# A gathered float32 table stored as three bfloat16 parts, and its one-hot matmuls as three bfloat16 products

## The edit

The third table holds, for each node, 3 x 256 bfloat16 values in place of 256 float32: `hi` is the product rounded to bfloat16 (ScalarE, from PSUM), `rest` the product less `hi` (VectorE, from PSUM), `mid` is `rest` rounded (ScalarE), and `lo` is `rest` less `mid` (GpSimd). They are staged in 24 buffers and stored tile by tile. A gathered row has 1536 bytes in place of 1024. The one-hot matrices of the third pass are written as bfloat16, and each visit is three bfloat16 matmuls that accumulate in PSUM. As the ring of 16 buffers is larger, four of them lie in a region that is in use before the pass, so 12 gathers in place of 16 are issued early.

```diff
@@ -159,7 +159,8 @@
         gtmp = gates[:, T * NE:2 * T * NE]
         gsml = sb("gsml", [P, 2 * T])
         ps = [ctx.enter_context(nc.psum_tensor(f"ps{b}", [P, 512], F32)) for b in range(8)]
-        table = [dram(f"table{n}", [T * P, D]) for n in range(3)]
+        table = [dram(f"table{n}", [T * P, D]) for n in range(2)]
+        table3 = dram("table3", [T * P, 3 * D], BF16)
         src_pad, dst_pad = dram("src_pad", [CHR, P], I32), dram("dst_pad", [CHR, P], I32)
         at_dram = dram("at_dram", [CHR], I32)
         h_sorted = dram("h_sorted", [ZERO + P, HID])
@@ -1515,7 +1516,11 @@
         gw = U[:, 3084:3092].rearrange("p (c n) -> p c n", c=2)
         gbr, lower = U[:, 3092:3096], U[:, 3096:3112]
         bend, spread = U[0:NG + 1, 3328:3584], U[0:NG + 1, 3584:3840]
-        hot = [U[:, 3840 + 512 * q:3840 + 512 * (q + 1)] for q in range(4)]
+        hot = [U[:, 3840 + 256 * q:3840 + 256 * (q + 1)].bitcast(BF16) for q in range(4)]
+        EARLY = 12
+        row3 = ([rows[:, u * 384:(u + 1) * 384].bitcast(BF16) for u in range(10)] +
+                [U[:, 4864 + u * 384:5248 + u * 384].bitcast(BF16) for u in range(2)] +
+                [work[:, u * 384:(u + 1) * 384].bitcast(BF16) for u in range(4)])
         gws = U[:, 5888:6912].rearrange("p (c n) -> p c n", c=2)
         c_row, W2 = U[:, 6912:7424], U[:, 7424:7936]
         m_row, m_xT, m_h, m_hT = (U[:, 7936 + q * D:7936 + (q + 1) * D] for q in range(4))
@@ -1533,14 +1538,20 @@
         yg = [rows[:, b * D:(b + 1) * D] for b in range(YG)]
         x3 = [rows[:, YG * D + b * (D + 1):YG * D + (b + 1) * (D + 1)] for b in range(4)]
         xT3 = [small[:, b * D:(b + 1) * D] for b in range(2)]
+        NST = 24
+        stage = [ACC[:, b * 384:(b + 1) * 384].bitcast(BF16) for b in range(NST)]
+        rest = [small[:, 2 * D + b * D:2 * D + (b + 1) * D] for b in range(2)] + [work[:, 512 + b * D:512 + (b + 1) * D] for b in range(2)]
         s_fw = sem("f_weights")
         N_FW = 3 + 3 * NG + NG + 5 + 3
         with nc.Block() as block:
-            xt, mm, tb = steps("h_", "xt mm tb")
+            xt, mm = steps("h_", "xt mm")
+            rs, lw = (Step(sem("h_" + n), 4) for n in "rest low".split())
+            hi_, md = sem("h_high"), sem("h_mid")
+            s_tabs = [sem(f"h_tab{b}") for b in range(8)]
             row, gr, tp = (Step(sem("h_" + n), 4) for n in "row gr tp".split())
             ya = Step(sem("h_ya"), YG)
             s_yg = [sem(f"h_yg{b}") for b in range(YG)]
-            s_w, s_sl, s_n, s_nf, s_one, s_tab, s_bs, s_k = (sem("h_" + n) for n in "w sl n nf one tab bs k".split())
+            s_w, s_sl, s_n, s_nf, s_one, s_bs, s_k = (sem("h_" + n) for n in "w sl n nf one bs k".split())
 
             @block.sync
             def _(sp):
@@ -1568,7 +1579,13 @@
                 sp.wait_ge(s_k, 4)
                 for e in range(NG):
                     ld(ew2[:, e, 64 * (e % 2):64 * (e % 2) + 64], A["L1_ffn_eW2"][e])
-                to_table(sp, 2, tb, s_tab)
+                for t in range(T):
+                    sp.wait_ge(*lw.after(t))
+                    if t >= 8:
+                        sp.wait_ge(s_tabs[t % 8], 16 * (t // 8))
+                    sp.dma_start(table3[t * P:(t + 1) * P, :], stage[t % NST]).then_inc(s_tabs[t % 8], 16)
+                for b in range(8):
+                    sp.wait_ge(s_tabs[b], 16 * ((T - 1 - b) // 8 + 1))
                 sp.wait_ge(s_fw, N_FW * 16)
 
             @block.gpsimd
@@ -1579,10 +1596,21 @@
                 g.memset(f_w[:, NG:NG + 1], 1.0).then_inc(s_k, 1)
                 for b in range(4):
                     g.memset(x3[b][:, D:D + 1], 1.0).then_inc(s_one, 1)
+                LOWLAG = 21
+                g.sem_inc(lw.sem, lw.depth)
+
+                def low(t):
+                    mid, lo = stage[t % NST][:, D:2 * D], stage[t % NST][:, 2 * D:3 * D]
+                    g.wait_ge(md, t + 1)
+                    g.tensor_tensor(lo, rest[t % 4], mid, ALU.subtract).then_inc(lw.sem, 1)
                 for t in range(T):
                     g.wait_ge(*ya.room(t))
                     g.indirect_dma_start(out=yg[t % YG], out_offset=None, in_=y_sorted,
                                          in_offset=bass.IndirectOffsetOnAxis(ap=pos_all[:, t:t + 1], axis=0)).then_inc(s_yg[t % YG], 16)
+                    if t >= LOWLAG:
+                        low(t - LOWLAG)
+                for t in range(T - LOWLAG, T):
+                    low(t)
                 g.wait_ge(s_w, 3 * 16)
                 g.tensor_tensor(b_row, b_row, b_row2, ALU.add).then_inc(s_bs, 1)
                 g.wait_ge(s_k, 4)
@@ -1596,20 +1624,30 @@
 
             @block.scalar
             def _(a):
-                start(a, row, tb)
-
-                def a_tb(t):
+                start(a, row)
+
+                def a_hi(t):
                     a.wait_ge(*mm.after(t))
-                    a.copy(ACC[:, t * D:(t + 1) * D], ps[2 + t % 2][:, 0:D]).then_inc(tb.sem, 1)
+                    if t >= NST:
+                        a.wait_ge(s_tabs[t % 8], 16 * ((t - NST) // 8 + 1))
+                    a.copy(stage[t % NST][:, 0:D], ps[2 + t % 2][:, 0:D]).then_inc(hi_, 1)
+
+                def a_mid(t):
+                    a.wait_ge(*rs.after(t))
+                    a.copy(stage[t % NST][:, D:2 * D], rest[t % 4]).then_inc(md, 1)
                 for t in range(T):
                     a.wait_ge(s_nf, t // HG + 1)
                     a.wait_ge(*gr.room(t))
                     a.activation(x3[t % 4][:, 0:D], XN[:, t * D:(t + 1) * D], ACT.Identity, bias=nmr[:, t:t + 1],
                                  scale=rstd[:, t:t + 1]).then_inc(row.sem, 1)
                     if t >= 2:
-                        a_tb(t - 2)
-                for t in (T - 2, T - 1):
-                    a_tb(t)
+                        a_hi(t - 2)
+                    if t >= 5:
+                        a_mid(t - 5)
+                for t in range(T, T + 5):
+                    if t - 2 < T:
+                        a_hi(t - 2)
+                    a_mid(t - 5)
 
             @block.tensor
             def _(pe):
@@ -1619,7 +1657,7 @@
 
                 def p_mm(t):
                     pe.wait_ge(*xt.after(t))
-                    pe.wait_ge(*tb.room(t))
+                    pe.wait_ge(*rs.room(t - 2 + rs.depth))
                     pe.matmul(ps[2 + t % 2][:, 0:D], xT3[t % 2][:, 0:P], wn[:, 0, :], start=True, stop=False)
                     pe.matmul(ps[2 + t % 2][:, 0:D], xT3[t % 2][:, P:D], wn[:, 1, :], start=False, stop=True).then_inc(mm.sem, 1)
                 for t in range(T):
@@ -1639,17 +1677,24 @@
 
             @block.vector
             def _(v):
-                start(v, xt, ya)
+                start(v, xt, ya, rs)
                 link = Chain(v, s_n)
 
                 def v_st(t):
                     v.wait_ge(*ya.after(t))
                     v.bn_stats(mv[:, t, :], XN[:, t * D:(t + 1) * D]).then_inc(s_sl, 1)
+
+                def v_rest(t):
+                    v.wait_ge(hi_, t + 1)
+                    v.wait_ge(*lw.room(t))
+                    v.tensor_tensor(rest[t % 4], ps[2 + t % 2][:, 0:D], stage[t % NST][:, 0:D], ALU.subtract).then_inc(rs.sem, 1)
 
                 def v_xt(t):
                     v.wait_ge(*tp.after(t))
                     v.wait_ge(*mm.room(t))
                     v.tensor_copy(xT3[t % 2], ps[t % 2][:, 0:D]).then_inc(xt.sem, 1)
+                    if t >= 2:
+                        v_rest(t - 2)
                 for g in range(T // HG + 1):
                     late = iter(range(max(0, HG * g - HG), HG * g))
                     for t in range(HG * g, HG * g + HG):
@@ -1678,6 +1723,8 @@
                                     v_xt(u)
                         group_factors(v, spread, c, newton[:, T:2 * T][:, c], newton[:, 0:T][:, c])
                         v.sem_inc(s_nf, 1)
+                for t in (T - 2, T - 1):
+                    v_rest(t)
 
 
         s_gr = [sem(f"j_g{u}") for u in range(RING // 2)]
@@ -1685,7 +1732,7 @@
 
         def gather3(g, x):
             u = x % RING
-            g.indirect_dma_start(out=rows[:, u * D:(u + 1) * D], out_offset=None, in_=table[2],
+            g.indirect_dma_start(out=row3[u], out_offset=None, in_=table3,
                                  in_offset=bass.IndirectOffsetOnAxis(ap=src_idx[:, x:x + 1], axis=0)).then_inc(s_gr[u // 2], 16)
 
         wqkv = ACC[:, 0:1536].rearrange("p (c n) -> p c n", c=2)
@@ -1727,7 +1774,7 @@
             def _(g):
                 g.memset(ACC[:, 3072:3328], 0.0).then_inc(s_z3, 1)
                 g.memset(nval, float(N)).then_inc(s_z3, 1)
-                for x in range(RING):
+                for x in range(EARLY):
                     gather3(g, x)
                 g.memset(ACC[:, ATMP:T * D], 0.0).then_inc(s_z3, 1)
 
@@ -1852,8 +1899,8 @@
 
             @block.gpsimd
             def _(g):
-                for x in range(RING, VIS):
-                    if x % 2 == 0:
+                for x in range(EARLY, VIS):
```

(6 more changed lines are left out.)

## The program it belongs to

```python
xn = _layernorm(x, axis=-1)
# _L1_gnn_ref
agg = segment_sum(xn[src], dst, n)                     # 106250 edges
deg = segment_sum(ones_like(dst), dst, n)
gnn = xn @ W_self + (agg / maximum(deg, 1)[:, None]) @ W_neigh + b
x = x + gnn + _L1_mix_ref(xn[None], ...)[0]            # attention over d x d, norm, MLP
x = x + _L1_ffn_ref(x, ...)                            # shared MLP + top-2 of 4 experts
```

## Baseline

| what | value |
|---|---|
| time, median of 3 runs | 4009.86 us (4007.39 to 4011.7) |
| the profiled execution: its time, its span | 4013.63 us, 4011.9 us |
| busy over the span: PE, DVE, ACT, POOL | 82%, 59%, 46%, 67% |
| 3000 to 3400 us (third pass): PE, DVE, ACT, POOL busy | 392.38, 309.24, 224.53, 291.61 us |
| the same: POOL instructions, granted clock, DMA share, GB/s | 304, 1.00, 0.37, 106 |
| 2700 to 2710 us (stage H): PE, DVE, ACT, POOL busy | 9.54, 8.80, 4.45, 4.61 us |
| 2740 to 2750 us (stage H): PE, DVE, ACT, POOL busy | 8.88, 8.89, 4.30, 0.00 us |
| 3960 to 3980 us (after the last gather): PE busy, POOL busy | 19.45, 0.00 us |

### Profiler output for the unedited kernel

The page is one execution under the profiler, slowest core; times in us unless marked ns, Lnnn a source line. Parts: engine busy times, 40 slices in busy tenths (PEclk is TensorE's granted clock), DMA queues, the critical chain, the costliest instruction groups (busy, mean ns, idle before and its releaser), DMA issues. The chain is left out here.

```text
span 4011.9 us, 58097 instructions
## 1 busy us (share of the span) xinstructions
PE 3279.2 (82%) x15028; PEld 2496.1 (62%) x15028; DVE 2373.8 (59%) x8480; ACT 1842.8 (46%) x4614; POOL 2695.6 (67%) x2858
## 2 busy tenths in 40 slices
PE   7866666666676677888888888678899999999999
PEld 4644444444444355666666676566688888888887
DVE  6434444444444455666666666355777777777776
ACT  4244444444443344454454444112455555555554
POOL 4177777777777677777777776134677777777773
PEclk9677887888877788899999999788899999999999
DMA  4253333333333334666666665743333333333331
GB/s 125 74 173 110 110 112 110 111 112 111 112 111 110 105 117 121 192 198 195 195 197 200 203 193 185 261 137 117 87 108 106 107 106 106 107 106 106 108 106 54
DMA packets 268650, 532.12 MB, mean 133 GB/s; under 512 B 57941, under 2 KB 165652, under 8 KB 268198
## 3 DMA queue, kind: packets, MB, share of 16 engines
q0 software_dynamic: 139296, 386.65, 32.9%
q1 hardware_dynamic: 129030, 141.78, 11.1%
HBM read 463.88 MB, written 64.34 MB: 132 GB/s over the span
## 5 line engine op out<-in xcount | busy, mean ns | idle before, releaser
L1688 POOL DMA_INDIRECT rows<-table,src_idx x880 | 845.6, 961 | 328.6 <-issue 230.9
L786 POOL DMA_INDIRECT rows<-table,src_idx x880 | 835.5, 949 | 268.1 <-issue 264.2
L1061 POOL DMA_INDIRECT rows<-table,src_idx x880 | 834.3, 948 | 267.9 <-issue 253.2
L880 DVE TENSOR_TENSOR AR<-AR,ps 128x256 f32 x880 | 370.8, 421 | 591.7 <-PE ps L837 528.4
L1224 DVE TENSOR_TENSOR AR<-AR,ps 128x256 f32 x880 | 370.3, 421 | 327.8 <-PE ps L1135 241.8
L1949 PE MATMUL ps<-rows,AR 128*128 128x256 f32 x1760 | 532.9, 391 | 12.2 <-issue 10.0
L837 PE MATMUL ps<-rows,work 128*128 128x256 f32 x880 | 330.8, 506 | 171.6 <-DMA rows<-table,src_idx 150.8
L2065 DVE TENSOR_TENSOR AR<-AR,ps 128x256 f32 x880 | 369.1, 419 | 109.8 <-PE ps L1949 25.1
L1135 PE MATMUL ps<-rows,work 128*128 128x256 f32 x1168 | 363.1, 420 | 77.2 <-DMA rows<-table,src_idx 70.8
L837 PEld LDWEIGHTS ps<-rows,work 128*128 128x128 f32 x880 | 195.9, 248 | 276.6 <-issue 147.3
L1949 PEld LDWEIGHTS ps<-rows,AR 128*128 128x128 f32 x1760 | 287.6, 192 | 82.5 <-issue 58.0
(11 more groups left out here) (509 smaller groups left out, 6760.7 us busy)
## 6 DMA issues: line engine op xcount, KB each, us to landing
AR<-in_L_ffn_Wd SPq DMA_DIRECT2D x48, 1024.0 KB, 7.3
rows<-table,src_idx POOLq DMA_INDIRECT x2640, 2.8
AR<-h_sorted SPq DMA_DIRECT2D x52, 512.0 KB, 3.9
table<-AR SPq DMA_DIRECT2D x147, 128.0 KB
AR<-in_x SPq DMA_DIRECT2D x4, 1536.0 KB
out_x<-XN SPq DMA_DIRECT2D x48, 128.0 KB
AR<-in_L_ffn_bd SPq DMA_DIRECT2D x40, 128.0 KB, 8.2
y_sorted<-AR SPq DMA_DIRECT2D x40, 128.0 KB
```

What stands on the lines that cost most here:

```text
L786: g.indirect_dma_start(out=rows[:, u * D:(u + 1) * D], out_offset=None, in_=table[0], in_offset=bass.IndirectOffsetOnAxis(ap=src_idx[:, x: ...
L880: v.tensor_tensor(acc, acc, pair(y), ALU.add).then_inc(s_av, 1)
L1061: g.indirect_dma_start(out=rows[:, u * D:(u + 1) * D], out_offset=None, in_=table[1], in_offset=bass.IndirectOffsetOnAxis(ap=src_idx[:, x: ...
L1688: g.indirect_dma_start(out=rows[:, u * D:(u + 1) * D], out_offset=None, in_=table[2], in_offset=bass.IndirectOffsetOnAxis(ap=src_idx[:, x: ...
```

## Measured

Change in run time: +0.35%.

| | before | after |
|---|---|---|
| time, median | 4010.78 us (10 runs, 4007.24 to 4018.96) | 4023.84 us (9 runs, 4018.97 to 4031.92) |
| ratio, 95% interval | | 1.0035 [1.0025, 1.0045] |
| span of the profiled execution | 4011.9 us | 4027.1 us |
| stage H | 115.5 us | 148.0 us |
| the attention stage behind it | 41.6 us | 38.6 us |

The kernel became slower by 13 us, 0.3%. The three stages are cut at the first GpSimd instruction of stage H (2657.5 us before, 2658.6 after), at the first one behind it, and at VectorE's clearing of the accumulator; the last row divides by GpSimd's instructions in 3000 to 3800 us, nearly all gathers. The sum +32.5 - 3.0 - 15.4, and 1.1 us by which stage H begins later, is the 15.2 us between the spans.

What follows compares the result with a forecast made beforehand. It took TensorE to set the third pass's pace before the change, with GpSimd's gathers limiting the gain. It summed 4010 - 54 (pass) + 19 (table-building stage) = 3975 us, 8 times in 10 between 3930 and 4025 us.

Steps and rivals of the forecast that it cites:

- 54 us gained in the third pass: Third pass: about 0.06 us per visit saved x 864, minus 52 us, and 2 us more at the end.
- 19 us lost in the stage that builds the table: Table-building stage: about 0.35 x 49, plus 17 us, and 2 us for the longer last chain of split and store.
- A bfloat16 product of 256 columns costs TensorE 0.11 us with its weight load hidden: Third pass: three products take 0.32 us against about 0.42, giving back 0.1 us per visit, 88 us over 880 visits.
- The gather's cost does not depend on the size of its rows: Third pass: the number of rows, not their 1.5 times larger size, sets a gather's cost; DMA engines, 37% busy, carry them.
- The 1.222 us: Third pass: GpSimd's cost of one gather, 0.962 us and 0.26 us of issue.
- The 1.255 us that it forecast: Third pass: time per visit after the change, from 1.316 us, since some waits and some lost clock remain.
- GpSimd is the next bound behind TensorE: Third pass: GpSimd's gathers, 1.222 us each, limit the gain, so a visit goes from 1.316 to about 1.255 us.
- The split costs 0.35 us per tile: Table-building stage: one added subtraction each on VectorE and GpSimd takes tiles from about 1.9 to 2.1 to 2.3 us.
- weight loads that are not hidden: Third pass: each product costs about 0.17 us, a visit 0.51, kernel near 4108 us; slower overall given 0.20.
- gathers slowed by their bytes: Third pass: larger rows slow the gathers, kernel also ending near 4108 us; slower overall given 0.20.

## Afterwards

### Why the prediction was wrong

It forecast 3975 us, faster, as the sum of 54 us gained in the third pass and 19 us lost in the stage that builds the table. The pass gained 15.4 us and the stage lost 32.5 us, and the kernel went from 4010.8 to 4023.8 us.

*A bfloat16 product of 256 columns costs TensorE 0.11 us with its weight load hidden, three save 0.1 us per visit.* Right: six of them start 0.11 us apart, and TensorE's busy time in the pass fell from 1157 to 1075 us, 0.093 us per visit.

*The gather's cost does not depend on the size of its rows.* Right for these two sizes: 957 ns for 1536-byte rows, 962 for 1024, and with VectorE relieved the gathers ran 1.25 us apart at 164 GB/s. The 1.222 us that the prediction added up for one was low, since its 0.26 us of issue is an average that takes in gathers which waited for TensorE instead; unblocked ones have 0.30 us between them and stood 1.25 us apart before the change too. The 1.255 us that it forecast was near GpSimd's bound.

*GpSimd is the next bound behind TensorE, so the pass goes to 1.255 us per visit.* This is the step that failed in the pass. The next bound was VectorE, whose share in the pass the prediction never weighed: 620 us busy of 800 before (77%), and of the 180 us of idle time only 14 were waits of its additions for TensorE. Shown by three runs. With one product per visit in place of three, the changed kernel took 4027.2 us, no less than its 4023.8. With VectorE's one-hot matrices left out of the changed kernel, it took 3978.8 us and a visit 1.252 us. With them left out of the kernel before, it took 3994.3 us in place of 4013.5, so VectorE was already holding TensorE up. Either engine relieved, the other held a visit at 1.292 us; with both at full work it took 1.314. So 0.1 us less on TensorE moved the pass by 0.022 us per visit, and then VectorE set it. The 77% hid this, since little of VectorE's idle time was spare: its largest wait before, 22.9 us of the 180, is for a step of its own. That the rest of it is register loads and gaps between dependent steps is argued and not shown.

*The split costs 0.35 us per tile, the slower of VectorE and GpSimd side by side.* The mechanism, added work on both engines, was right; the term was too small: 32.5 us, 0.66 per tile, where 0.35 x 49 and 2 us make 19. The prediction took the two engines as independent. With all of the split left out, but its stores kept, the stage took 115.0 us, as before the change (115.5), and the kernel 3993.4 us. With GpSimd's subtraction alone left out it took 122.5 us, and the kernel 3998.6 us. So 25.5 us come with GpSimd's subtraction, and only 7.5 with VectorE's own: its 49 subtractions added 15.6 us of busy time there, about half of which took the place of waits. GpSimd's subtraction stretches VectorE: its addition of two SBUF operands needs 0.92 us when it starts just behind it, 0.48 with none beside it, and over the stage VectorE's busy time falls from 106.3 to 91.9 us when the subtraction goes. The other 11 us of the 25.5 are VectorE's waits: by the traces 4.4 us are for GpSimd to free one of the four `rest` buffers, 3.9 lie at the end of the stage, where GpSimd's last subtractions and the last stores follow VectorE's, and 2.7 are longer waits for TensorE's transposes. That TensorE's lower clock (0.84 in the stage, 0.90 before) made these 2.7 us is not shown.

The Trainium skill says in "SBUF — State Buffer", section "Who interferes with whom", that a VectorE instruction with two SBUF inputs contends with a GpSimd instruction that reads SBUF, and that one with at most one SBUF input, outside the two-port modes, does not. This trace agrees on two SBUF inputs and on inputs from PSUM: the addition of two SBUF operands went from 476 to 698 ns in the stage, while the copy out of PSUM (419 and 415 ns) and the subtraction with one operand in PSUM (414 ns) kept their time. An integer step with one SBUF input was stretched as well (the last section has its times); whether it ran in a two-port mode no run here shows.

The main cause of the measured outcome: the split put 32.5 us into the stage that builds the table, 25.5 of them through GpSimd's subtraction, and the pass could give back only 15.4 us, because VectorE took over the pace from TensorE. Without that one subtraction on GpSimd, which leaves the third part constant and the split incomplete, the kernel took 0.2% less than the kernel before (ratio 0.9981 [0.9969, 0.9992]).

The ways to a slower kernel that were named, weight loads that are not hidden and gathers slowed by their bytes, did not occur (products 0.11 us apart, gathers of 957 ns). So it is luck, and no support for the forecast, that 4023.8 us still lies within its 3930 to 4025 us.

### What to carry to other kernels

An engine that is 98% busy need not be the only bound. Before its work is cut, look at what the other engines do in the same stretch with their waits on themselves counted in, and how little they wait for the busy one: VectorE at 77% busy, waiting 14 us of 800 for TensorE's products, held nearly the same pace here (1.292 us per visit, where both engines together made 1.314). Leave out a piece of that engine's work in the kernel before, and see whether the time moves, ahead of building the change.

Work given to GpSimd beside VectorE was not free for VectorE here. Price it with VectorE's two-operand SBUF instructions stretched by GpSimd's, or leave that work out once and time the stage.

### What the runs showed of the hardware that was not expected

With one product per visit TensorE's granted clock fell to 0.93 in 3000 to 3800 us, a mean over its levels of 2.4 and 1.2 GHz, with TensorE 82% busy; with three products it was 1.00, the upper level, at 92%. So part of the time that was taken from TensorE was taken back by its clock.

A small VectorE instruction was hit as hard as a large one: in stage H the seven integer multiply-and-add steps at line 223, of 128x7 elements and one SBUF input, took 565 ns on the mean, and 189 with GpSimd's subtractions left out. The four that ran beside such a subtraction took 0.52 to 0.98 us, the three with none beside them 0.17.
